# Column sums of the quantised context: eight matmuls per half against ones, or seven additions on GpSimd and one matmul

### Which function is being tuned?

```python
def fake_quant(x, scale, zp):
    s = scale.reshape(())
    z = zp.reshape(())
    q = jnp.clip(jnp.round(x / s + z), QMIN, QMAX)
    return (q - z) * s
...
q1 = fake_quant(x1, x1_scale, x1_zp)
q2 = fake_quant(x2, x2_scale, x2_zp)
return jnp.matmul(q1, q2)
...
x = x + _L0_xattn_ref(_layernorm(x, axis=-1), ctx_4096, ...)
```

### Which lines change?

GpSimd adds up the eight blocks of `bq` as they are quantised, in float16, in the upper half of `ctab` (integers up to 1024, which float16 holds exactly). TensorE then needs one matmul for each half of 512 columns instead of eight; the matrix of ones becomes float16. These two matmuls stand at steps 21 and 50 (`SUM_AT`), and VectorE computes the table one step later, at 22 and 51. The product itself stays at steps 24 and 53.

```diff
--- before.py
+++ after.py
@@ -164,7 +164,7 @@
     ts_sb = alloc(one, "ts_sb", [128, 2, 512], F32R)
     l0 = ExitStack()
     identb = alloc(l0, "identb", [128, 128], BF16)
-    onesb = alloc(l0, "onesb", [128, 128], BF16)
+    onesb = alloc(l0, "onesb", [128, 128], F16)
     bq = alloc(l0, "bq", [128, 8, 1024], BF16)
     a1T = alloc(l0, "a1T", [128, 8, 512], BF16)
     a_sb = alloc(l0, "a_sb", [128, 2, 1024], BF16)
@@ -263,6 +263,10 @@
             return spare[:, hl, :]
         return slots[:, s if s < 6 else s - 1, hl, :]
 
+    def sums():
+
+        return ctab[:, 512:1024].bitcast(F16)
+
     def vhl(o, hl):
         return vhl_sb[:, o, hl, :]
 
@@ -348,6 +352,8 @@
     C_QUANTISE_AT = {0: 0, 5: 1, 7: 2, 9: 3, 11: 4, 13: 5, 15: 6, 17: 7, 25: 8, 27: 9, 37: 10, 39: 11, 41: 12, 43: 13,
                      45: 14, 47: 15}
     L0_AT = {24: 0, 53: 1}
+
+    SUM_AT = {21: 0, 50: 1}
     FFN_NORM_AT = {49: 0, 55: 1, 57: 2, 59: 3}
     FFN_TURN_AT = {56: 0, 58: 1}
     BIAS_AT = {56: 0, 57: 1, 60: 2, 61: 3}
@@ -441,6 +447,7 @@
     p_lo = signal("p_lo", LO_ON_POOL)
     p_ku = signal("p_ku", KS)
     p_klo = signal("p_klo", KS)
+    p_cs = signal("p_cs", [n for n in range(16) if n % 8])
     p_xb = signal("p_xb", range(8))
     p_wlo = signal("p_wlo", range(len(W_ORDER)))
     p_qu = signal("p_qu", heads)
@@ -790,17 +797,19 @@
                 m = e.transpose(pb[:, k * 128:k * 128 + 128], a_sb[:, tile % 2, k * 128:k * 128 + 128], identb[:, :])
             m.then_inc(t_atr.sem, 1)
 
+        def sum_product(b):
+            e.wait_ge(p_cs.sem, p_cs[8 * b + 7])
+            if b == 0:
+                e.wait_ge(d_const["onesb"].sem, 16)
+            else:
+                e.wait_ge(v_l0.sem, v_l0[0, 7, 0])
+            for nh in range(2):
+                e.matmul(bank(4 + nh), onesb[:, :], sums()[:, nh * 512:nh * 512 + 512], start=True, stop=True).then_inc(
+                    t_l0.sem, 1)
+
         def l0_product(b):
             e.wait_ge(a_a1T.sem, a_a1T[4 * b + 3])
             e.wait_ge(v_bq.sem, v_bq[f"x{8 * b + 7}"])
-            if b == 0:
-                e.wait_ge(d_const["onesb"].sem, 16)
-            else:
-                e.wait_ge(v_l0.sem, v_l0[0, 7, 0])
-            for nh in range(2):
-                for k in range(8):
-                    m = e.matmul(bank(4 + nh), onesb[:, :], bq[:, k, nh * 512:nh * 512 + 512], start=k == 0, stop=k == 7)
-                m.then_inc(t_l0.sem, 1)
             for n in range(8):
                 i, nh = n // 2, n % 2
                 if n in (1, 2):
@@ -854,6 +863,8 @@
             s = group[0]
             if s in L0_AT:
                 l0_product(L0_AT[s])
+            if s in SUM_AT:
+                sum_product(SUM_AT[s])
             kv_products(group)
             if s in A_TURN_AT:
                 a_turn(A_TURN_AT[s])
@@ -1247,14 +1258,19 @@
             e.wait_ge(v_q.sem, v_q["x", n])
             e.tensor_scalar(bq[:, n % 8, :], q, MAGIC + 255.0, -(MAGIC + 128.0), ALU.min, ALU.add).then_inc(v_bq.sem, 1)
 
-        def l0_end(b):
+        def l0_rows(b):
             rows = R[:, 4 * b:4 * b + 4]
             e.wait_ge(a_rs.sem, a_rs[4 * b + 3])
             e.tensor_scalar(rows, rows, scal[:, 7:8], None, ALU.mult).then_inc(v_rows.sem, 1)
+
+        def table(b):
             for nh in range(2):
                 e.wait_ge(t_l0.sem, t_l0[b, "c", nh])
                 e.tensor_scalar(ctab[:, nh * 512:nh * 512 + 512], bank(4 + nh), scal[:, 6:7], scal[:, 9:10], ALU.mult,
                                 ALU.add).then_inc(v_ctab.sem, 1)
+
+        def l0_end(b):
+            l0_rows(b)
             for n in range(8):
                 i, nh = n // 2, n % 2
                 tile = 4 * b + i
@@ -1373,6 +1389,8 @@
             s = group[0]
             for r in halves_done(s):
                 v_end(r)
+            if s - 1 in SUM_AT:
+                table(SUM_AT[s - 1])
             if s in L0_AT:
                 l0_end(L0_AT[s])
             if s == 32:
@@ -1943,6 +1961,16 @@
             e.wait_ge(a_khi.sem, a_khi[s])
             e.tensor_tensor(khl[:, s % 2, 1, :], u, f32(khl[:, s % 2, 0, :]), ALU.subtract).then_inc(p_klo.sem, 1)
 
+        def sum_up(n):
+
+            e.wait_ge(v_bq.sem, v_bq[f"x{n}"])
+            if n == 9:
+
+                e.wait_ge(v_l0.sem, v_l0[0, 7, 0])
+            if n % 8 > 1:
+                e.wait_ge(p_cs.sem, p_cs[n - 1])
+            e.tensor_tensor(sums(), bq[:, 0, :] if n % 8 == 1 else sums(), bq[:, n % 8, :], ALU.add).then_inc(p_cs.sem, 1)
+
         def bias(tile):
             x = x_tile(tile)
             e.wait_ge(v_h.sem, v_h["f", tile])
@@ -1955,6 +1983,8 @@
                 if s % 4 == 1 and s % 32 > 1 and s < 60:
                     split_lo(f"w{s // 2 + 2}")
                 kv_end(s)
+                if C_QUANTISE_AT.get(s, 0) % 8:
+                    sum_up(C_QUANTISE_AT[s])
                 if s in BIAS_AT:
                     bias(BIAS_AT[s])
         bias(4)
@@ -2049,7 +2079,7 @@
     arrays = {
         "identf": np.eye(128, dtype=np.float32),
         "identb": np.eye(128).astype(ml_dtypes.bfloat16),
-        "onesb": np.ones((128, 128), ml_dtypes.bfloat16),
+        "onesb": np.ones((128, 128), np.float16),
         "x": f["x"].reshape(8, 128, 1024),
         "ctx": ctx.reshape(2, 8, 128, 1024),
         "ctxT": ctx.transpose(0, 2, 1).reshape(2, 8, 128, 1024),
```

More of the change, by code:

```diff
@@ L791, in a_turn @@
             m.then_inc(t_atr.sem, 1)
-        def l0_product(b):
-            e.wait_ge(a_a1T.sem, a_a1T[4 * b + 3])
-            e.wait_ge(v_bq.sem, v_bq[f"x{8 * b + 7}"])
+        def sum_product(b):
+            e.wait_ge(p_cs.sem, p_cs[8 * b + 7])
             if b == 0:
@@ L800, in l0_product @@
             for nh in range(2):
-                for k in range(8):
-                    m = e.matmul(bank(4 + nh), onesb[:, :], bq[:, k, nh * 512:nh * 512 + 512], start=k == 0, stop=k == 7)
-                m.then_inc(t_l0.sem, 1)
+                e.matmul(bank(4 + nh), onesb[:, :], sums()[:, nh * 512:nh * 512 + 512], start=True, stop=True).then_inc(
+                    t_l0.sem, 1)
+        def l0_product(b):
+            e.wait_ge(a_a1T.sem, a_a1T[4 * b + 3])
+            e.wait_ge(v_bq.sem, v_bq[f"x{8 * b + 7}"])
             for n in range(8):
```

### What does the profiler show before the change?

The page is one execution under the profiler, slowest core; times in us unless marked ns, Lnnn a source line. Parts: engine busy times, 40 slices in busy tenths (PEclk is TensorE's granted clock), DMA queues, the critical chain, the costliest instruction groups (busy, mean ns, idle before and its releaser), DMA issues.

```text
span 2075.6 us, 25557 instructions
## 1 busy us (share of the span) xinstructions
PE 2027.1 (98%) x9140; PEld 1523.9 (73%) x9144; DVE 1588.0 (77%) x2880; ACT 1004.6 (48%) x1418; POOL 704.6 (34%) x481
## 2 busy tenths in 40 slices
PE   8999999999989999999999999999999999999899
PEld 6877786877757777777777776777777777777587
DVE  5886786667677888887888878788788888888644
ACT  3432331222365555655556555555565555655400
POOL 1342342501134333343333333434334333342400
PEclk9999999999999999999999999999999999999999
DMA  7543552322988788787877899878687787777712
GB/s 267 172 162 121 183 173 94 130 72 82 333 168 178 142 187 165 146 183 142 185 166 146 189 248 224 204 151 185 141 173 172 152 183 142 173 155 150 203 61 72
DMA packets 654942, 341.11 MB, mean 164 GB/s; under 512 B 574720, under 2 KB 591360, under 8 KB 652768
## 3 DMA queue, kind: packets, MB, share of 16 engines
q1 hardware_dynamic: 654816, 339.48, 68.1%
HBM read 152.76 MB, written 44.04 MB: 95 GB/s over the span
## 4 chain that ended last, share of the span: by engine, by line
PE 84%; DVE 6%; DMA 4%; issue 2%; ACT 2%; POOL 2%; SPq 0%; ACTq 0%; DVEq 0%
PE ps L43 27%; PE ps L45 27%; PE ps L44 27%; PE ps L811 1%; DMA pT<-pp 1%; DMA raw<-in_ctx 1%; POOL u_sb L1942 1%; DVE t_sb L1153 1%; DVE pp L1506 1%; DVE psb L1489 1%; DMA h_scratch<-khl 0%; DVE vhl_sb L1224 0%; DMA raw<-in_ctxT 0%; DVE u_sb L1153 0%; ACT wh L1641 0%
## 5 line engine op out<-in xcount | busy, mean ns | idle before, releaser
L1828 ACT ACTIVATE psb<-psb,st 128x1024 f32<-128x1024 f32 x256 | 295.1, 1153 | 233.3 <-DVE st L1492 233.3
L1506 DVE SCALAR_TENSOR_TENSOR pp<-psb,st,pp 128x1024 f16<-128x1024 f32 x256 | 396.8, 1550 | 5.1 <-ACT pp L1835 3.0
L1489 DVE CUSTOM_DVE_ANT_0 psb<-ps,mask 128x1024 f32<-128x1024 f32 x256 | 313.3, 1224 | 102.2 <-PE ps L45 95.4
L1835 ACT ACTIVATE pp<-psb,st 128x1024 f16<-128x1024 f32 x256 | 293.8, 1148 | 143.8 <-DVE st L1501 140.3
L1966 POOL TENSOR_TENSOR wol<-araw,woh 128x512 fp32r<-128x512 f32 x128 | 168.0, 1313 | 441.1 <-ACT woh L1787 441.1
L1966 POOL TENSOR_TENSOR wql<-araw,wqh 128x512 fp32r<-128x512 f32 x128 | 165.3, 1292 | 331.1 <-ACT wqh L1787 331.1
L1153 DVE TENSOR_TENSOR x_lo<-ps,x_lo 128x512 f32<-128x512 f32 x264 | 180.9, 686 | 49.8 <-PE ps L45 49.8
L43 PE MATMUL ps<-woh,osb 128*128 128x512 f32 x512 | 201.7, 394 | 8.2 <-DVE x_lo L1153 4.1
L43 PE MATMUL ps<-ksb,qsb 128*128 128x512 f32 x512 | 200.9, 392 | 8.9 <-DVE st L1489 5.8
L45 PE MATMUL ps<-ksb,qsb 128*128 128x512 f32 x512 | 200.1, 391 | 0.0
L44 PE MATMUL ps<-wol,osb 128*128 128x512 f32 x512 | 200.0, 391 | 0.0
(11 more groups left out here) (252 smaller groups left out, 4062.4 us busy)
## 6 DMA issues: line engine op xcount, KB each, us to landing
araw<-in_wq SPq DMA_DIRECT2D x128, 256.0 KB, 4.9
araw<-in_wo SPq DMA_DIRECT2D x128, 256.0 KB, 4.5
k_scratch<-khl SPq DMA_DIRECT2D x32, 512.0 KB, 3.5
ksb<-k_scratch SPq DMA_DIRECT2D x16, 1024.0 KB, 6.0
raw<-in_wv SPq DMA_DIRECT2D x16, 512.0 KB, 4.5
raw<-in_ctxT SPq DMA_DIRECT2D x16, 512.0 KB, 4.5
raw<-in_wk SPq DMA_DIRECT2D x16, 512.0 KB, 5.4
raw<-in_ctx SPq DMA_DIRECT2D x16, 512.0 KB, 4.8
```

The source lines that it names most:

```text
L1489: e.tensor_tensor_reduce(out=psb[:, n % 3, :], in0=pair(n % 2 * 2), in1=mask[:, i, :], scale=1.0, scalar=LOWEST, op0=ALU.add, op1=ALU.max, ...
L1506: e.scalar_tensor_tensor(out=pp[:, r, 1024:2048], in0=psb[:, r, :], scalar=st[:, n // 4 % 4, 16 + i:17 + i], in1=pp[:, r, 0:1024], op0=ALU ...
L1828: e.activation(P, P, ACT.Exp, bias=c[:, 4 + i:5 + i], accum_out=c[:, 8 + i:9 + i]).then_inc(a_exp.sem, 1)
L1835: e.activation(pp[:, r, 0:1024], psb[:, r, :], ACT.Copy, scale=st[:, n // 4 % 4, 16 + i:17 + i]).then_inc(a_ph.sem, 1)
```

### How fast was the old version?

| | before |
|---|---|
| time, median of 3 (lowest to highest) | 2079.47 us (2077.05 to 2081.04) |
| the profiled execution: its own time / its span | 2077.44 us / 2075.6 us |
| TensorE matmuls busy | 2027.1 us, 98% |
| VectorE busy | 1588.0 us, 77% |
| ScalarE busy | 1004.6 us, 48% |
| GpSimd busy | 704.6 us, 34% |
| granted TensorE clock | 0.996 |
| TensorE's share of the chain that ended last | 84% |

### What happened to the run time?

Run time stayed within half a per cent, down by 0.30%.

The changed kernel takes 2075.50 us (median of 16 runs, 2070.68 to 2081.09), the kernel before beside it 2082.16 us (16 runs, 2077.05 to 2085.73). The ratio is 0.9970, with a 95% interval of 0.9963 to 0.9977: by this ratio 6.2 us faster, between 4.8 and 7.7 us (the two medians as they stand are 6.7 us apart). Measured a second time, beside some of the experiments (12 runs, the kernel before 23), the ratio was 0.9984 (0.9974 to 0.9993), or 3.3 us. The two intervals overlap narrowly.

A forecast was written before the change was run, and what follows sets the result against it. TensorE was taken to bound the kernel where the change acts. Gains of 2.8 us (first context) and 3.0 us (second) make 5.8 us; less a guessed 0.5 us, this gave 2074.2 us, between 2070.5 and 2078.5 us.

The forecast's parts named there:

- within 0.2%: Whole kernel: forecast outcome that the changed kernel's time stays within 0.2% of the kernel before, chance 0.24.
- faster: Whole kernel: forecast outcome that the change makes it faster, chance 0.70; slower had 0.06.
- the stated range: Whole kernel: the forecast time lies between 2070.5 and 2078.5 us, with 2074.2 us expected.
- TensorE bounds it, and the gain is its matmuls: Around both quantised products: TensorE, busy for 98% of the span, hardly stops; matmuls taken off it cost 0.216 us each.
- The first product gives 2.8 us, since TensorE comes to wait for VectorE's first eviction until 152.3 us: First context: five products left end at 160.9 us instead of 164.19 us; less 0.43 us for two matmuls placed earlier, 2.8 us.
- The second product gives 3.0 us, with nothing in the way: Second context: 14 matmuls less on TensorE at 0.216 us each give 3.0 us.
- GpSimd's additions are off the path, as it idles for two thirds of the span: GpSimd: its 14 additions of 128x1024 are off the path; a float32 subtraction of that shape takes 2.39 us.
- 0.5 us for format switches and for gain lost in the steps fed by DMA: Guessed deduction of 0.5 us: two more switches between number formats, and gain lost in the DMA-fed steps that follow.

### Why was the prediction right, and where a step of it missed?

The change made the kernel faster by 6.2 us (4.8 to 7.7) in the first measurement and by 3.3 us (1.5 to 5.4) in the second; 5.3 us were forecast, from 2079.5 us to 2074.2 us. The main cause is that TensorE, which bounds this part, has 28 matmuls less of 0.216 us, 6.0 us in all, and that the table, computed earlier, no longer stops it (1.25 us). Part of that is given back in two waits, for VectorE's first evictions (2.8 us and 1.3 us in the two traces) and for GpSimd's last addition (1.4 us and 1.5 us). With both waits taken away (the first product one half later, the second sums one half later) TensorE reached the feed-forward layer 7.0 us earlier than the kernel before did with GpSimd's additions added, which is close to the 6.0 us and the old wait of 1.3 us together. The changed kernel itself reached it 2.6 us and 4.5 us earlier in its two traces.

**How much of it was luck.** The sum had no term for the wait for GpSimd, of 1.4 us and more. Up to the feed-forward layer the forecast gains of 2.8 us and 3.0 us make 5.8 us, and the two traces of the changed kernel show 2.4 us and 4.2 us against the kernel before. That the first measurement (6.2 us) came so near the forecast is therefore in part luck. The second (3.3 us, ratio 0.9984) falls in what was forecast as "within 0.2%" with a chance of 0.24, and not in "faster"; its time, 2078.26 us, lies just inside the stated range.

**TensorE bounds it, and the gain is its matmuls.** Right. Neither half of the change does it alone: with only the table moved forward and the sums still on TensorE, the ratio to before was 0.9992; with the sums on GpSimd and the table still right ahead of the product it was 0.9999. The forecast had said half of why: at the first product the end is set by VectorE, not by the number of matmuls. The other half it did not have: with the late table TensorE stood for 4.28 us, the clock then fell to half for a stretch that cost 1.7 us, and the first batch came out 2.0 us worse, against 3.0 us gained at the second.

**The first product gives 2.8 us, since TensorE comes to wait for VectorE's first eviction until 152.3 us.** Right in mechanism, and in one trace nearly to the number: the wait ended at 152.32 us and the next key and value matmul began at 160.81 us, where 160.9 us was forecast. In the other trace of the same kernel it ended at 154.14 us, 1.8 us later: 1.1 us because a VectorE instruction of 0.23 us took 1.33 us beside a GpSimd addition and delayed the eviction, and 0.7 us because the whole trace was that much later there already. The next key and value matmul began at 163.21 us there. At the transposes of step 29, which lie behind the first product, the two traces are 3.4 us and 1.0 us ahead of the kernel before, where 2.8 us was forecast.

**The second product gives 3.0 us, with nothing in the way.** In the kernel with the late table, where the sums stand right ahead of the product, its batch came out 3.0 us ahead of the kernel before with the additions alone. In the changed kernel the product itself ran without a stop too, but TensorE waited ahead of the sums: from the transposes of step 29 to the feed-forward layer its two traces gained 1.4 us and 0.9 us.

**GpSimd's additions are off the path, as it idles for two thirds of the span.** This is the step that failed. Thirteen of the fourteen are off the path, and all of them cost nothing when added to the kernel before (ratio 1.0000). The last one is on it: the eighth block was quantised by 306.5 us, GpSimd first finished a key half and then added until 310.05 us, and TensorE, already at step 50, waited 1.41 us (1.48 us in the second trace). The busy share said nothing about this; it was a question of which of its instructions TensorE waits for. With the first product and the second sums both moved one half later, the wait was gone; with the first product alone moved, TensorE came by sooner and waited 2.20 us.

**0.5 us for format switches and for gain lost in the steps fed by DMA.** A guess. The switches cost nothing that the trace shows: from the matmul ahead of the first float16 sums (128.86 us) to the second behind them (129.76 us) pass 0.90 us, which is what two matmuls of 0.216 us and two of 0.227 us take in a stream without a switch (0.89 us). TensorE's two waits of more than 1 us for weights that VectorE splits came to 2.6 us before and 2.9 us in both traces of the changed kernel, but to 2.8 us also in the kernel before with the additions alone; so some 0.3 us at most went there. The larger losses behind the products were of another kind: stretches at half clock of 1.7 us each. The kernel before has one at 436 us, the changed kernel has none there in its first trace and one at 432 us in its second.

**Open:** the traces show 2.6 and 4.5 us of gain up to the feed-forward layer, and the first 16 runs showed 6.2 us. Whether the rest is scatter or comes from the attention part wasn't settled. From the first to the last score matmul the traces of all kernels took between 1365 and 1372 us, with no order in it by kernel, and the second measurement (3.3 us) fits without such a rest. The falls of the clock do not account for it: over the whole trace they cost 8.6 us before and 6.8 us and 10.3 us in the two traces of the changed kernel.

### What carries over to other kernels?

Before you count matmuls taken off a bound TensorE as gain, ask what the next piece waits for: here the end of the first product was set by VectorE's arrival, and less work ahead of it alone became idle time, and then a lower clock. Of the work moved to an engine that was mostly idle, only the last instruction cost anything here; for that one, take its place in the engine's program and compare its end with the moment at which TensorE comes by. When two halves of a change each give next to nothing, look whether one removes the work and the other the wait that would take its place.

### What did the runs show of the hardware?

The granted clock fell in portions of one size. Read in windows of 4 us, one less the clock times the width and summed, each fall cost 1.7 us, and the eight traces have four to six of them. One came after a wait of 4.28 us, with TensorE idle, and one after a wait of 2.20 us, while after a wait of 2.36 us in another trace the clock stayed at 1.00. Others came with hardly any idle time: between 436 and 460 us the kernel before has one, behind 16 matmuls of only 8 columns and a wait of half a microsecond, and the changed kernel has none in the same work (both lines are windows with the granted clock ahead of the DMA share, the first from before, the second from after):

```profile
436.00:460.00 24.00, 23.51 (x106) 19.50 (x105) 10.82 (x26) 2.93 (x6) 4.76 (x2) 0.93 0.07 23
```

```profile
434.00:458.00 24.00, 23.54 (x117) 19.83 (x116) 10.46 (x25) 2.90 (x7) 4.76 (x2) 1.00 0.07 23
```

Of eight traces three have a fall here and five have none, and two traces of the same kernel differ in it.

A VectorE instruction on 128x4 numbers (L1264 in the changed kernel) ran 16 times in the eight traces. Eight times it took 0.22 or 0.23 us. Six times it began in the middle of a GpSimd instruction, took 0.42 to 0.57 us and ended 0.02 to 0.04 us after that one. Twice it began within 0.05 us of a GpSimd instruction and took 1.33 us, again until that one's end. The Trainium skill, SBUF — State Buffer, section "Who interferes with whom", says that such a VectorE operation can take the port pair that it shares with GpSimd, and that whoever comes first holds it for a whole instruction. By this, the trace agrees that VectorE was held until the end of the GpSimd instruction. Which came first it cannot tell: the recorded start of VectorE's was the earlier by 0.05 us in the trace with 1.33 us and in five others with 0.23 us.

GpSimd's addition of 128x1024 in float16 took 2.14 us, its subtraction of the same shape in float32 2.40 us (median of 13). With half the bytes, and another operation, it was about a tenth shorter.
